# Ten indexed column moves handed from GpSimd to the DMA queues of SyncE and ScalarE, row by row, in a two-layer graph network

### What does this kernel compute?

```python
h = jnp.maximum(_layernorm(x, axis=-1), 0.0)
x = x + _L0_gnn_ref(h, edge_weight, edge_attr_3, edge_index, w1, b1, w2, b2)   # out.at[dst].add(msg(h[src]))
h = jnp.maximum(_layernorm(x, axis=-1), 0.0)
x = x + _L1_gnn_ref(h, edge_index, w, fc_w, fc_b, bias)
# inside the second layer:
hp = jnp.einsum('nf,hfo->hno', h, w)
e = leaky_relu(a_src[:, src] + a_dst[:, dst] + fc_b[0], 0.2)
e = jnp.exp(e - segment_max(e.T, src).T[:, src])
att = e / segment_sum(e.T, src).T[:, src]
out = segment_sum(att[:, :, None] * hp[:, dst, :], src).mean(axis=0) + bias
```

### Which lines change?

SP moves three columns instead of two in the second stage. Their row numbers are first written to a DRAM table and read back as one row on one partition each, so that one register load takes 16 of them. In layer 1 SP gathers, row by row, the last `dst` column of chunks 3, 5, 7, 9, 11, 12 and 13; up to chunk 8 the rows of one column are cut into pieces that follow the fill stores: 10, 10 and 44 rows, the first 64 rows of chunk n during the fill tiles of chunk n - 2 and the other 64 during those of chunk n - 1. ACT gathers the last `src` column of chunks 10 and 12 in two halves, after its work on chunks n - 2 and n - 1. POOL leaves these ten columns out, and DVE also waits for the single rows before it joins such a chunk.

```diff
@@ -40,7 +40,11 @@
 RECORD = 8
 DMA = 16
 LANES = 5
-SP_COLS = 2
+SP_LOAD = 16
+SP_PIECES = ((0, 10), (10, 20), (20, 64))
+SP_COLS = 3
+SP_CHUNKS = (3,5,7,9,11,12,13,)
+ACT_CHUNKS = (10,12,)
 GATHERED = DMA * GROUP
 
 
@@ -152,7 +156,9 @@
 
 def l_landed(n):
 
-    return GATHERED * lane_chunks(n % LANES) + 2 * GATHERED * (n // LANES + 1)
+    by_sp = sum(m in SP_CHUNKS for m in range(n % LANES, n + 1, LANES))
+    by_act = sum(m in ACT_CHUNKS for m in range(n % LANES, n + 1, LANES))
+    return GATHERED * lane_chunks(n % LANES) + 2 * GATHERED * (n // LANES + 1) - DMA * (by_sp + by_act)
 
 
 def sort_slots():
@@ -189,6 +195,7 @@
         pay_dram = nc.dram_tensor("pay_dram", [P * SORT_COLS], F32).ap()
         records = nc.dram_tensor("records", [SLOTS, RECORD], F32).ap()
         dist_row = nc.dram_tensor("dist_row", [COLS, P], F32).ap()
+        sp_idx_dram = nc.dram_tensor("sp_idx_dram", [SP_COLS + len(SP_CHUNKS) + len(ACT_CHUNKS), P], I32).ap()
         states = nc.dram_tensor("states", [SLOTS, STATE], F32).ap()
 
 
@@ -323,6 +330,7 @@
         pay = sb("pay", [P, COLS])
         idx_dst_s = sb("idx_dst_s", [P, COLS], I32)
         idx_out = sb("idx_out", [P, COLS], I32)
+        sp_idx = sb("sp_idx", [SP_COLS + len(SP_CHUNKS) + len(ACT_CHUNKS), P], I32)
         masks = sb("masks", [P, CHUNKS, HEADS, SEEDED])
         before = sb("before", [1, 1])
         unsorted = sb("unsorted", [P, 1])
@@ -417,7 +425,9 @@
         masked, joined, summed_up = ([sem(f"{n}{k}") for k in range(2)] for n in ("masked", "joined", "summed_up"))
         ended, ends_turned, chained, carried = map(sem, ("ended", "ends_turned", "chained", "carried"))
         carry_out = [sem("carry_out0"), sem("carry_out1")]
-        singles_out = sem("singles_out")
+        singles_out, sp_idx_out, sp_idx_in = map(sem, ("singles_out", "sp_idx_out", "sp_idx_in"))
+        singles_in = [sem("singles_in0"), sem("singles_in1")]
+        act_singles_in = sem("act_singles_in")
         rows_ready = sem("rows_ready")
         scattered = [sem(f"scattered{k}") for k in range(LANES)]
         sorting, sorted_out, srcorder_in, idx_ready = map(
@@ -585,17 +595,32 @@
                             pair_load(m + 1)
                         pair_store(m)
 
+            def sp_indices(first, columns, there):
+
+                for k, column in enumerate(columns, first):
+                    sp.dma_start(sp_idx_dram[k].rearrange("(p o) -> p o", o=1), column).then_inc(sp_idx_out, DMA)
+                end = first + len(columns)
+                sp.wait_ge(sp_idx_out, DMA * end)
+                sp.dma_start(sp_idx[first:end], sp_idx_dram[first:end]).then_inc(sp_idx_in, DMA)
+                sp.wait_ge(sp_idx_in, DMA * there)
+
+            def sp_rows(k, first, end, most, move):
+                for p in range(first, end, SP_LOAD):
+                    _, at = nc.values_load_multi_w_load_instructions(
+                        sp_idx[k:k + 1, p:min(p + SP_LOAD, end)], engines=[mybir.EngineType.SP],
+                        min_val=0, max_val=most,
+                        skip_runtime_bounds_check_because="the vector engine computes them from node numbers")
+                    for q, row in enumerate(at):
+                        move(p + q, row)
+
+            sp_indices(0, [idx_dst[:, GROUP - 1 - k:GROUP - k] for k in range(SP_COLS)], 1)
             for b in range(2):
                 sp.wait_ge(tile_out[b], DMA * len(TILES) // 2)
             sp.wait_ge(dumps_in, DMA)
             sp.wait_ge(rows_ready, 1)
-            for p in range(P):
-                _, at = nc.values_load_multi_w_load_instructions(
-                    idx_dst[p:p + 1, GROUP - SP_COLS:GROUP], engines=[mybir.EngineType.SP], min_val=0, max_val=2 * NODES + SLOTS - 1,
-                    skip_runtime_bounds_check_because="the vector engine computes them from node numbers below NODES")
-                for k, row in enumerate(at):
-                    c = GROUP - SP_COLS + k
-                    sp.dma_start(halves1[bass.ds(row, 1)], rows[p:p + 1, c]).then_inc(singles_out, DMA)
+            for k in range(SP_COLS):
+                sp_rows(k, 0, P, 2 * NODES + SLOTS - 1, lambda p, row: sp.dma_start(
+                    halves1[bass.ds(row, 1)], rows[p:p + 1, GROUP - 1 - k]).then_inc(singles_out, DMA))
 
             sp.wait_ge(sorting, SORT_STEPS)
             sorted_pairs(sorted_out, srcorder_in, key_ext[:], pay[:])
@@ -615,10 +640,29 @@
             for k in range(LANES):
                 sp.wait_ge(scattered[k], s_landed(k, lane_chunks(k)))
             fill_load(0)
+            sp.wait_ge(idx_ready, 3)
+            sp_indices(SP_COLS, [idx_dst_s[:, (n + 1) * GROUP - 1:(n + 1) * GROUP] for n in SP_CHUNKS]
+                       + [idx_src[:, (n + 1) * GROUP - 1:(n + 1) * GROUP] for n in ACT_CHUNKS], 2)
+
+            def sp_gather(n, first, end):
+                if n in SP_CHUNKS:
+                    if first == 0 and n >= 2:
+                        sp.wait_ge(l_joined, n - 1)
+                    sp_rows(SP_COLS + SP_CHUNKS.index(n), first, end, NODES, lambda p, row: sp.dma_start(
+                        lring[p:p + 1, n % 2, 2 * GROUP - 1], nodes1[bass.ds(row, 1)]).then_inc(singles_in[SP_CHUNKS.index(n) % 2], DMA))
+
             for m in range(len(TILES)):
                 if m + 1 < len(TILES):
                     fill_load(m + 1)
                 fill_store(m)
+                n, (first, end) = m // FILL_TILES + 1, SP_PIECES[m % FILL_TILES]
+                if n <= len(TILES) // FILL_TILES:
+                    sp_gather(n, P // 2 + first, P // 2 + end)
+                    sp_gather(n + 1, first, end)
+            n = len(TILES) // FILL_TILES + 1
+            sp_gather(n, P // 2, P)
+            for n in range(n + 1, CHUNKS):
+                sp_gather(n, 0, P)
             for b in range(2):
                 sp.wait_ge(fill_out[b], DMA * len(TILES) // 2)
                 sp.wait_ge(state_out[b], DMA * CHUNKS // 2)
@@ -714,7 +758,7 @@
                 if n >= 2:
                     pool.wait_ge(l_joined, n - 1)
                 for k, idx in enumerate((idx_src, idx_dst_s)):
-                    for t in range(GROUP):
+                    for t in range(GROUP - (n in (ACT_CHUNKS, SP_CHUNKS)[k])):
                         c = n * GROUP + t
                         pool.indirect_dma_start(lring[:, b, k * GROUP + t], None, nodes1,
                                                 bass.IndirectOffsetOnAxis(ap=idx[:, c:c + 1], axis=0)
@@ -920,8 +964,25 @@
                         act.wait_ge(m_mixed, n * 4 + g - 1)
                     act.activation(wT[:, g % 2, 0:width], turns[g % 2][:, 0:width], ACT.Copy).then_inc(m_wT, 1)
 
+            def act_gather(n, first, end):
+                if n not in ACT_CHUNKS:
+                    return
+                k = SP_COLS + len(SP_CHUNKS) + ACT_CHUNKS.index(n)
+                act.wait_ge(sp_idx_in, 2 * DMA)
+                act.wait_ge(l_joined, n - 1)
+                for p in range(first, end, SP_LOAD):
+                    _, at = nc.values_load_multi_w_load_instructions(
+                        sp_idx[k:k + 1, p:p + SP_LOAD], engines=[mybir.EngineType.Activation],
+                        min_val=0, max_val=NODES,
+                        skip_runtime_bounds_check_because="the vector engine computes them from node numbers")
+                    for q, row in enumerate(at):
+                        act.dma_start(lring[p + q:p + q + 1, n % 2, GROUP - 1], nodes1[bass.ds(row, 1)]
+                                      ).then_inc(act_singles_in, DMA)
+
             for n in range(CHUNKS):
                 layer1_chunk(n, n % 2)
+                act_gather(n + 1, P // 2, P)
+                act_gather(n + 2, 0, P // 2)
 
             act.wait_ge(shift_ready, 1)
             act.activation(scale[:], shift[:], ACT.Exp).then_inc(shift_exped, 1)
@@ -1487,6 +1548,11 @@
 
             def normalize(n, b):
                 dve.wait_ge(gathered[n % LANES], l_landed(n))
+                if n in ACT_CHUNKS:
+                    dve.wait_ge(act_singles_in, DMA * P * (ACT_CHUNKS.index(n) + 1))
+                if n in SP_CHUNKS:
+                    k = SP_CHUNKS.index(n)
+                    dve.wait_ge(singles_in[k % 2], DMA * P * (k // 2 + 1))
                 dve.tensor_reduce(joined_rows, lring[:, b].rearrange("p s (two f) -> p s f two", two=2), AX.X, ALU.add
                                   ).then_inc(l_joined, 1)
                 dve.wait_ge(l_joined, n + 1)
```

### What does the profiler show before the change?

One profiled execution on the slowest core, in us unless ns is written; L12 is line 12 of the kernel. 1 busy time (PEld: TensorE's weight loads), 2 busy tenths in 40 slices (PEclk: granted clock), 3 DMA queues, 4 the chain that ended last, 5 costly groups with the idle time before them and its releaser, 6 DMA issues.

```text
span 1252.6 us, 11418 instructions
## 1 busy us (share of the span) xinstructions
PE 539.1 (43%) x2732; PEld 453.2 (36%) x2732; DVE 828.5 (66%) x1957; ACT 413.1 (33%) x1375; POOL 943.8 (75%) x992
## 2 busy tenths in 40 slices
PE   0699999999941110014434333444222412130000
PEld 0388887788830000014434333444222412130000
DVE  7879997999979997068898889865362433610000
ACT  3757765877413332012222222333021220200000
POOL 7777777777777777777777777777777777777776
PEclk9999997999985555555555555555555555555555
DMA  6999999210000001245555665421201102010000
GB/s 173 210 246 252 236 236 241 59 42 16 14 14 14 14 13 28 91 134 187 175 183 181 208 192 195 155 65 48 59 18 53 55 18 58 13 43 11 12 11 11
DMA packets 149932, 124.72 MB, mean 100 GB/s; under 512 B 120308, under 2 KB 131221, under 8 KB 143652
## 3 DMA queue, kind: packets, MB, share of 16 engines
q1 hardware_dynamic: 116052, 87.99, 23.7%
q0 software_dynamic: 31504, 22.24, 9.0%
q10 hardware_dynamic: 2304, 13.72, 2.6%
HBM read 65.38 MB, written 62.09 MB: 102 GB/s over the span
## 4 chain that ended last, share of the span: by engine, by line
POOL 46%; issue 15%; POOLq 0%
POOL arena L719 30%; POOL out_dram L727 15%; POOL halves L704 1%; POOLq L178 0%; POOL end_state L745 0%; POOL out_dram L749 0%; POOLq L724 0%; POOLq L731 0%; POOLq L711 0%; POOLq L744 0%; POOLq L737 0%
## 5 line engine op out<-in xcount | busy, mean ns | idle before, releaser
L727 POOL DMA_INDIRECT out_dram<-rows,idx_out x196 | 190.8, 973 | 59.7 <-issue 59.7
L704 POOL DMA_INDIRECT halves<-rows,idx_dst x194 | 190.2, 980 | 59.2 <-issue 58.9
L719 POOL DMA_INDIRECT arena<-halves,idx_src x196 | 185.3, 946 | 61.5 <-issue 61.5
L719 POOL DMA_INDIRECT arena<-halves,idx_dst_s x196 | 185.0, 944 | 59.7 <-issue 59.7
L646 POOL DMA_INDIRECT rows<-in_x_dram,idx_src x182 | 173.8, 955 | 55.5 <-issue 55.5
L972 PE MATMUL psM<-w2p,arena 65*128 65x384 f32 x392 | 174.4, 532 | 28.6 <-ACT arena L807 17.9
L983 PEld LDWEIGHTS psR<-prods,ident 128*128 128x128 f32 x896 | 128.3, 201 | 42.8 <-DVE prods L1280 5.1
L1063 PE MATMUL psR<-ident,hd 128*128 128x128 f32 x112 | 30.9, 432 | 227.4 <-DVE hd L1547 227.4
L983 PE MATMUL psR<-prods,ident 128*128 128x112 f32 x896 | 127.2, 283 | 3.0 <-DVE prods L1280 3.0
L1490 DVE TENSOR_REDUCE arena<-arena 128x896 f32<-128x1792 f32 x14 | 28.5, 2033 | 145.5 <-DMA arena<-halves,idx_dst_s 145.5
L1063 PEld LDWEIGHTS psR<-ident,hd 128*128 128x128 f32 x112 | 22.7, 240 | 228.9 <-DVE hd L1547 228.9
(11 more groups left out here) (237 smaller groups left out, 1494.1 us busy)
## 6 DMA issues: line engine op xcount, KB each, us to landing
halves<-paired SPq DMA_DIRECT2D x24, 1024.0 KB, 7.0
paired<-halves SPq DMA_DIRECT2D x24, 1024.0 KB, 8.0
states<-hd ACTq DMA_DIRECT2D x14, 952.0 KB, 3.9
paired<-in_x_dram SPq DMA_DIRECT2D x24, 512.0 KB
out_dram<-prods SPq DMA_DIRECT2D x24, 512.0 KB, 3.1
arena<-dist_row SPq DMA_DIRECT2D x14, 448.0 KB
halves<-rows SPq DMA_DIRECT2D x256, 0.1 KB
halves<-in_x_dram SPq DMA_DIRECT2D x1, 3152.0 KB
```

What stands on the lines that cost most here:

```text
L704: pool.indirect_dma_start(halves1, bass.IndirectOffsetOnAxis(ap=idx_dst[:, c:c + 1], axis=0), rows[:, c], None).then_inc(scattered[n % LAN ...
L719: pool.indirect_dma_start(lring[:, b, k * GROUP + t], None, nodes1, bass.IndirectOffsetOnAxis(ap=idx[:, c:c + 1], axis=0)).then_inc(gather ...
L727: pool.indirect_dma_start(out, bass.IndirectOffsetOnAxis(ap=idx_out[:, c:c + 1], axis=0), rows[:, c], None, bounds_check=bound, oob_is_err ...
```

### How fast was the old version?

| | us |
|---|---|
| time before, median of 3 runs | 1255.71 (1253.68 to 1256.62) |
| the profiled execution, its own time | 1254.44 |
| its span in the profile | 1252.6 |
| POOL busy | 943.8 (75%), 992 instructions |
| DVE busy | 828.5 (66%) |
| ACT busy | 413.1 (33%) |
| PE busy | 539.1 (43%) |

### What was expected?

The prediction took POOL's successive gathers to set layer 1's end. 1256 plus 26 us of late fill store minus 6 for five later columns gave 1276, taken as 1273 us with part of the lag absorbed; range 1242 to 1286.

### What happened to the run time?

New time over old: 1.0353, so slower.

| | before | after |
|---|---|---|
| time, median | 1254.7 us (1253.65 to 1256.62, 4 runs) | 1298.17 us (1296.58 to 1303.91, 4 runs) |
| the profiled execution | 1254.44 us | 1303.91 us |
| its span | 1252.6 us | 1302.1 us |

The kernel is slower: ratio 1.0353, 95% interval 1.0316 to 1.0389, so +43.5 us by the medians. The profiled execution after is the slowest of its four, so its parts add up to a little more than the medians differ by.

The account below looks back on a forecast made before the run.

Parts of the forecast that it names:

- POOL's price of a column: Layer 1: POOL spends 0.944 us busy and 0.30 us of issue, 1.25 us a column; ten columns fewer save 12.5 us.
- the second stage's 384 rows: Second stage: SP's rows take 192 us from about 285 and end near 477, staying ahead of the sort.
- The second half of a column: Layer 1, chunks 3, 5, 7: last 44 rows start behind the third fill store; chunk 3 joined about 656, not 645.
- The landing: Join of chunk 3: after 22 us of rows, an estimated 2 us until they have landed.
- The strongest other side: Rival: SP's row costs 0.3 us or less, or DVE catches up; lag within slack, 1243 us; faster has chance 0.30.
- DVE would win back a part of the lag: Layer 1, between chunks: part of the lag absorbed, so 1273 us is taken instead of the summed 1276.
- the lag a column: Chunks 3, 5, 7: each adds 10 to 11 us, plus about 4 through SP's next fill load; about 43 by chunk 8.
- The register load: SP's row cost: load is 0.75 us, a row without it 0.45, with one load for sixteen about 0.50.
- The slack: Last fill store: landed at 880 where POOL's first write to the output began at 853.5, 26 us late.

### Why was the prediction right in direction and short in size?

**The main cause.** Up to chunk 8 of the second layer SP carries the fill tiles: it loads a block of the output, DVE adds the bias, SP stores it. DVE also joins the gathered rows of each chunk, and only then may POOL fill that buffer again. The change makes SP gather, in this same stage, the last `dst` column of chunks 3, 5 and 7, one row a DMA, and these three columns make the whole loss. With the three back on POOL and all else of the change kept, the kernel took 1245.5 us, 8.5 us less than before; with them it took 1298.2. They make DVE late by up to 70 us at the join of chunk 8, and POOL, which sets the end, then waits 43.6 us for joins and 17.7 us for the last fill store, where it had waited for neither.

**POOL's price of a column: right.** I put ten columns at 1.25 us each, 12.5 us. The seven columns that could be taken without harm gave 8.5 us. That SP would end the second stage's 384 rows before the sort was right as well: its rows ended at 485.6 us (start 471.33 plus 14.31 of the last group in the trace), the sort near 495.6. I had said 477.

**The second half of a column: right.** I said that the last 44 rows of such a column start only behind the third fill store of the chunk before, that DVE has no idle time to take this up (1.65 us of 35.1 a chunk), and that the lag adds up. With only the rows 64 to 127 of each column moved, chunk 3 was joined at 657.7 us, where I had forecast 656. The landing that I estimated at 2 us took about 1.1: in the changed kernel the last of the rows was issued at 667.2 and the join started at 668.24. The strongest other side, a row cost of 0.3 us or less, did not come about: in the second stage 384 rows took 188.4 us with all their loads (297.2 to 485.6), 0.49 a row against the 0.50 that I took. That DVE would win back a part of the lag did not come about either: it was 23.2, 47.0 and 70.0 us at the joins of chunks 3, 5 and 7.

**The step that failed: the lag a column, in which the first half had no term.** I put the lag at 10 to 11 us for the rows that DVE waits for at the join and about 4 for what these same rows do to the next fill load, 14 to 15 in all and 43 by chunk 8, so that the last fill store would be issued at 877. (830.6 + 43 is 874; that sum was 3 us off.) Measured: 23 us at the join of chunk 3, 23.7 more from there to the join of chunk 5 (93.7 us against 70), 70.5 by chunk 8, and the store at 906.1. From the store on the sum was right in form: POOL's first write to the output came 54.8 us later than before, where I had put 26, and the columns saved behind it gave back 5.3 us, where I had put 6.

- *The first half, put at nothing.* What I had added up is a kernel that moves only the rows 64 to 127 of each column. With the rows 0 to 63 left out it took 1273.3 us, with the join of chunk 8 41 us late and the last fill store at 876.2, close to the 1273, 43 and 877 of the forecast. That it fits so closely is in part luck, as the landing was shorter and the register loads longer than I had put. The first halves, for which nobody waits yet, make the rest: 25 us of time. They keep SP from the next fill load, for which DVE stood idle for 8.58 us in chunk 2, and the third fill store of that chunk was issued at 642.07 us instead of 632.50. The same shows without any join that waits for a row: with all rows of these columns sent to a buffer that nobody reads, and POOL gathering the columns too, the kernel still took 1274.9 us, 29 more than without the rows. SP's round of three fill tiles (fill DMAs, 64 rows, five register loads) had become longer, 41 to 42 us, than the 35 us that POOL takes for a chunk, so SP was itself a bottleneck.
- *The register load.* I took 0.75 us, from loads of two numbers. A load of sixteen takes 1.24 us at the median over the whole of the changed kernel, and 1.9 to 4.0 us where it stands right behind a fill store of 512 KB. With the first load of each piece put ahead of the fill DMAs, the median in this stretch fell from 1.92 to 1.23 us and the time from 1298.2 to 1289.1 (one run). So this term is worth about 9 us. It overlaps with the first: the slow loads stand in both halves.

The Trainium skill, "DMA: Bandwidth & Descriptors", section "Latency and other measured facts", gives about 600 ns as the floor of such a load. The traces agree that it is a floor: 652 ns is the shortest one before, for two numbers, and a load of sixteen took up to 4028 ns after.

**The slack.** I counted 26 us of wait at the last fill store and named no wait for joins. POOL has about 33 us between the earliest join of a chunk and the latest that doesn't stop it (an estimate: a chunk of 35 us less the join of 2), which the lag exceeds from chunk 5 on: it waited 19.0, 2.0 and 22.6 us there, and 17.7 at the fill store. At the last fill store the slack is smaller: with the columns of chunks 3, 5 and 7 on POOL the store was issued at 834.6 us and POOL came to need it at 850.3, so about 14 us once the store has landed. It had been about 21 before; the first half of chunk 9's column, which SP also moves between fill tiles, takes the difference. The slack also explains the shape of the loss: the first such column added 4.3 us (1245.5 to 1249.8), the second 27.0 (1276.8), the third 21.4 (1298.2). Each makes DVE some 23 us late; the first lag is mostly taken up by slack (POOL waited 7.1 us, at the last fill store alone), the next two are paid almost in full.

**Where lateness was free.** Behind chunk 9 POOL also writes rows to the output and takes 53 us a chunk. ScalarE's two columns left DVE idle for 40 us at a time, chunk 12 was joined 76 us later than before (1089.35 against 1013.64, with chunks 3, 5, 7 back on POOL), and still POOL waited for no join and the kernel was faster by the full price of the columns. Row moves cost nothing there and 53 us between chunks 3 and 8.

The same page of the Trainium skill says, in "Issuing engines are not separate DMA queues", that spreading DMAs over engines saves only the time to initiate one, "which is usually small relative to the DMA itself". Here it is not small: a DMA of one row of 256 bytes holds SP for about 0.42 us (ten rows in 4.02), and the join of chunk 3 could start about 1.1 us after its last row was issued. A column takes about 63 us of SP with its loads (128 x 0.49), to save POOL 1.25.

**What stays open.** Why a register load right behind a fill DMA is slow was not tested. How much of the loss is the wait at the join and how much is SP's occupation was not separated: rows that nobody waits for leave 1274.9 us, but no kernel has the wait at the join without SP's occupation, as the one with second halves only (1273.3) has both. In the changed kernel, from 560 us to the join of chunk 8, DVE stood idle for 48.1 us ahead of the joins that wait for rows and for 37.9 us ahead of late fill loads. Four of the kernels with an altered row scheme ran once only: the buffer that nobody reads, the second halves, the loads put ahead, and chunks 3 and 5 alone.

### What carries over to other kernels?

Before work is handed to an engine that "only issues DMAs", add up its round in the stage where it will stand: here 64 rows, five register loads and six fill DMAs made 41 us against a period of 35, and the profile counts none of it as busy. A helper that another engine waits for in order (SP for the fill tiles) passes its lateness on to all that this engine does, so look at the idle time of that engine, not at that of the helper. And place such work where the stage has slack: the columns of chunk 9 and behind were worth their full 1.25 us each, those ahead of it cost up to 27 us each, and the first of them looks nearly harmless because slack hides it.

### What did the runs show of the hardware that I had not expected?

- A register load of sixteen numbers took 1.24 us at the median against 0.75 for one of two, but 1.9 to 4.0 us right behind the issue of a 512 KB store; with the first load of each piece put ahead of those DMAs the median in this stretch was 1.23 us and the longest 2.36.
- Single-row DMAs cost the issuing engine the same on SP and on ScalarE: 44 rows in 21.8 us and 64 rows in 30.1 us, with all their register loads but the first, 0.49 and 0.47 us a row.
- 896 rows moved one by one by SP while POOL gathered hardly slowed its gathers: 0.946 us for a `dst` column after, 0.944 before; 0.951 and 0.946 for a `src` column.
- Nor did single rows make the 1 MB fill loads land later: 5.7 us from issue to landing at the median, with the rows sent aside and in the changed kernel, against 8.0 before.
